# Sorted edges padded to pairs of tiles that share one source block number: 132 groups in place of 118

### What does this kernel compute?

```python
msg = xw[r] * norm[:, None]                          # gcn, twice
out = jax.ops.segment_sum(msg, c, num_segments=num_nodes)
...
msg = msg + jnp.where((edge_type == r)[:, None], x_src @ W[r], 0)   # rgcn, twice
agg = jax.ops.segment_sum(msg * norm[:, None], dst, num_segments=num_nodes)
...
x = node_attr[dst]                                   # tensor layer, twice
msg_s = jnp.einsum('ei,eij->ej', x, wa) * inv
out = _seg_mean(msg, src, N)
...
msg = jnp.einsum('eoi,ei->eo', weights, x[src])      # edge layer
out = out.at[dst].add(msg)
x = _layernorm(x + out, axis=-1)                     # after each block
```

### Which lines change?

A bucket is padded to whole pairs of tiles (256 edges) in place of single tiles, and a run to whole groups of four pairs. Both tiles of a pair then have the same source block, so that there are four source numbers for each group, each used for two tiles, and four are loaded in place of eight. The bound on the number of groups becomes 132. To make room in SBUF, the ring of cells and the block of filler share memory with `mixed`, and `hidden` is cut to the half that was used.

```diff
+PAIR = 2 * EP
+GP = G // 2
+SPAIRS = (EDGES + BUCKETS * (PAIR - 1)) // PAIR + WIN * (GP - 1)
+SGROUPS = 2 * -(-(SPAIRS // GP) // 2)
-SGROUPS = 2 * -(-((EDGES + BUCKETS * (EP - 1)) // EP + WIN * (G - 1)) // (2 * G))
...
-        cell = sb("cell", [EP, 2, G, CELL])
-        mixed = sb("mixed", [P, HI, EDGE_COLS])
+        mixed_flat = sb("mixed", [EP, HI * EDGE_COLS])
+        mixed = mixed_flat[0:P, :].rearrange("p (h c) -> p h c", h=HI)
+        cell = mixed_flat[:, 0:2 * G * CELL].rearrange("p (s g c) -> p s g c", s=2, g=G)
...
-        hidden = sb("hidden", [EP, 2, G * EP])
+        hidden = sb("hidden", [EP, 2, G // 2 * EP])
...
-        windows = sb("windows", [1, 2, EP * G], u16)
+        windows = sb("windows", [1, 2, SGROUPS * GP], u16)
...
             def source_values(i, s):
-                    windows[0:1, 0, group_of(2 * i + s)], engines=[mybir.EngineType.PE], ...
-                return values
+                    windows[0:1, 0, bass.ds((2 * i + s) * GP, GP)], engines=[mybir.EngineType.PE], ...
+                return [values[j // 2] for j in range(G)]
             def run_value(i, s):
-                    windows[0:1, 1, bass.ds((2 * i + s) * G, 1)], ...
+                    windows[0:1, 1, bass.ds((2 * i + s) * GP, 1)], ...
...
-            ts(x_t, bank(2)[:, 0:EP], float(EP - 1), 1.0 / EP, ALU.add, ALU.mult)
+            ts(x_t, bank(2)[:, 0:EP], float(PAIR - 1), 1.0 / PAIR, ALU.add, ALU.mult)
...
-            ts(run_pad, run, float(G - 1), 1.0 / G, ALU.add, ALU.mult)
+            ts(run_pad, run, float(GP - 1), 1.0 / GP, ALU.add, ALU.mult)
...
-            ts(first, first, float(EP), None, ALU.mult)
+            ts(first, first, float(PAIR), None, ALU.mult)
```

More of the change, by code:

```diff
@@ L162, in gnn_kernel @@
         tau_i = lo_wide[:, :, :].rearrange("p s c -> p (s c)").bitcast(i32)[:, 512:512 + G]
-        blank = sb("blank", [EP, 8, CELL])
+        blank = mixed_flat[:, 2 * G * CELL:2 * G * CELL + 8 * CELL].rearrange("p (q c) -> p q c", q=8)
         counted = scratch.bitcast(bf16)[:, 0:2 * G * C_ALL].rearrange("p (s g c) -> p s g c", s=2, g=G)
@@ L354, in _ @@
             sp.wait_ge(windows_out, 16)
-            sp.dma_start(windows[:, :, :], windows_of.unsqueeze(0)).then_inc(windows_in, 16)
+            sp.dma_start(windows[:, :, :], windows_of[:, 0:SGROUPS * GP].unsqueeze(0)).then_inc(windows_in, 16)
             for s in range(2):
@@ L772, in source_values @@
                 _, values = nc.values_load_multi_w_load_instructions(
-                    windows[0:1, 0, group_of(2 * i + s)], engines=[mybir.EngineType.PE], min_val=0, max_val=HI - 1,
+                    windows[0:1, 0, bass.ds((2 * i + s) * GP, GP)], engines=[mybir.EngineType.PE], min_val=0, max_val=HI - 1,
                     skip_runtime_bounds_check_because="the window numbers are made on the chip and clamped there")
-                return values
+                return [values[j // 2] for j in range(G)]
             def run_value(i, s):
                 _, values = nc.values_load_multi_w_load_instructions(
-                    windows[0:1, 1, bass.ds((2 * i + s) * G, 1)], engines=[mybir.EngineType.PE], min_val=0,
+                    windows[0:1, 1, bass.ds((2 * i + s) * GP, 1)], engines=[mybir.EngineType.PE], min_val=0,
                     max_val=WIN - 1,
@@ L1270, in _ @@
             tt(run_over, run_over, run_pad, ALU.subtract)
-            stt(run, run_over, float(G), run, ALU.mult, ALU.subtract)
+            stt(run, run_over, float(GP), run, ALU.mult, ALU.subtract)
             tt(by_run[:, :, HI - 1], by_run[:, :, HI - 1], run, ALU.add)
```

### What does the profiler show before the change?

One profiled execution on the slowest core, in us unless ns is written; L12 is line 12 of the kernel. 1 busy time (PEld: TensorE's weight loads), 2 busy tenths in 40 slices (PEclk: granted clock), 3 DMA queues, 4 the chain that ended last, 5 costly groups with the idle time before them and its releaser, 6 DMA issues. The chain is left out here.

```text
span 7312.8 us, 162460 instructions
## 1 busy us (share of the span) xinstructions
PE 5140.2 (70%) x43132; PEld 3425.8 (47%) x43133; DVE 5083.4 (70%) x8798; ACT 3276.3 (45%) x8343; POOL 2591.9 (35%) x3632
## 2 busy tenths in 40 slices
PE   4444445777666666677767777788878888867676
PEld 1222222444344444455545555555546666645555
DVE  8666665444688777555555555999989999965555
ACT  0433333333211111366656666555555555546665
POOL 1777776000133333111111111555544444411111
PEclk9667666888655555555555555777778888866666
DMA  4111112666544222111111111222211121112221
GB/s 186 49 47 48 49 48 69 207 208 207 157 123 123 79 62 63 36 42 40 41 32 42 40 41 40 60 63 63 63 53 55 55 56 57 55 30 44 45 44 38
DMA packets 482760, 522.83 MB, mean 71 GB/s; under 512 B 173289, under 2 KB 264551, under 8 KB 482728
## 3 DMA queue, kind: packets, MB, share of 16 engines
q1 hardware_dynamic: 425512, 418.85, 20.7%
q10 hardware_dynamic: 32128, 77.83, 3.1%
q0 software_dynamic: 25088, 25.74, 1.1%
HBM read 356.65 MB, written 165.58 MB: 71 GB/s over the span
## 5 line engine op out<-in xcount | busy, mean ns | idle before, releaser
L965 PE MATMUL ps<-parts,turned 128*128 x16992 | 1630.1, 258 | 382.0 <-issue 369.4
L630 ACT ACTIVATE od<-iota,lo_ring 128x128 bf16<-128x128 f32 x4720 | 1443.4, 388 | 885.1 <-PE ps L996 390.0
L965 PEld LDWEIGHTS ps<-parts,turned 128*128 128x128 bf16 x16992 | 1320.5, 112 | 870.3 <-issue 660.4
L552 POOL TENSOR_TENSOR rest<-message,pieces 128x128 f32<-128x128 f32 (+1 forms) x826 | 517.0, 626 | 2587.8 <-ACT pieces L705 2587.8
L996 PE MATMUL ps<-spr,od 128*128 128x240 bf16 x3776 | 818.1, 396 | 249.2 <-issue 183.5
L547 POOL TENSOR_TENSOR prod<-prod 128x640 f32<-128x640 f32 x472 | 690.0, 1462 | 853.6 <-DVE prod L1539 853.6
L515 POOL DMA_INDIRECT sorted_cells<-cell,row_at x784 | 823.5, 1050 | 398.4 <-issue 247.0
L1007 PE MATMUL ps<-wfc,hidden 49*128 49x320 f32 x3776 | 838.2, 568 | 79.8 <-DVE prod L1539 68.0
L1539 DVE TENSOR_TENSOR prod<-ps,chosen 128x640 f32<-128x640 f32 x944 | 733.6, 813 | 54.4 <-DVE tsum L1553 23.5
L1482 DVE TENSOR_TENSOR prod<-ps,region 128x1024 f32<-128x1024 f32 x236 | 288.9, 1224 | 663.2 <-PE ps L965 663.2
L705 ACT CAST pieces<-message 128x128 bf16<-128x128 f32 (+1 forms) x826 | 249.6, 302 | 1079.3 <-DVE message L1465 608.9
(11 more groups left out here) (242 smaller groups left out, 6586.4 us busy)
## 6 DMA issues: line engine op xcount, KB each, us to landing
turned<-turned_src SPq DMA_DIRECT2D x472, 256.0 KB, 2.7
lo_wide<-lo_rows SPq DMA_DIRECT2D x236, 256.0 KB, 4.0
turned<-turned_dst SPq DMA_DIRECT2D x236, 256.0 KB, 2.7
hidden_all<-prod ACTq DMA_DIRECT2D x118, 384.0 KB, 3.6
hidden<-hidden_all SPq DMA_DIRECT2D x472, 96.0 KB, 2.3
sorted_cells<-blank ACTq DMA_DIRECT2D x2, 15104.0 KB, 70.4
cell<-sorted_cells SPq DMA_DIRECT2D x118, 256.0 KB, 4.3
turned_dst<-turned SPq DMA_DIRECT2D x118, 256.0 KB, 4.4
```

The costliest lines, as they stand in the source:

```text
L552: T.tensor_tensor(rest[:, s, :, 0:width], message[:, s, :, 0:width], pieces[:, s, :, 0:width], ALU.subtract).then_inc(q.rest_ready, 1)
L630: last = A.activation(to[:, j, :], iota[:, 0:EP], ACT.Abs, bias=lo(j), scale=-1.0)
L965: last = M.matmul(o, lhs, view[:, part, bass.ds(of[j] * width, width)], start=part == 0, stop=part == PARTS - 1)
```

### What were the times without the change?

| what | us |
|---|---|
| median of 3 runs | 7317.0 (7310.99 to 7318.03) |
| the profiled execution's own time | 7315.66 |
| span of the profiled execution | 7312.8 |
| load and sort, 0 to 1238 | 1238 |
| preparation, 1238 to 1925 | 687 |
| gcn1, 1925 to 2435 | 510 |
| gcn2, 2475 to 2968 | 493 |
| rel1, 3012 to 3751 | 739 |
| rel2, 3806 to 4551 | 745 |
| ten1, 4582 to 5440 | 858 |
| ten2, 5475 to 6452 | 977 |
| edge, 6515 to 7300 | 785 |

### Faster or slower?

Change in run time: -3.2%.

The changed kernel took 7084.0 us (median of 4 runs, 7076.86 to 7087.77) where the kernel before took 7317.5 us (median of 4 runs, 7310.99 to 7324.41). The ratio is 0.968, with a 95% interval of 0.9663 to 0.9696: 3.2% faster. The prediction was 7980 us, slower by 9%.

A forecast was written before the change was run, and what follows sets the result against it. The prediction took the group count to lie on every stage's critical path, with 5794 us going by groups. It summed 7317 + 687 (padding) - 10 (filling and draining) - 15 (smaller loads) to about 7980 us, range 7890 to 8030 us.

The forecast's parts named there:

- the padding: All stages behind the sort: 132 groups in place of 118 add 687 us, less perhaps 10 us for filling and draining loops.
- The tensor passes: Scatters of ten1 and ten2: VectorE is busy 95% of the time, so loads are hidden and fewer save nothing.
- the size of the load: Gathers by source in five passes: four loads fewer save some 0.02 us per group, 15 us over 132 groups each.
- the address work: Address work behind TensorE's loads: no term in the sum, named only in the strongest way to no loss.
- strongest way to no loss: Every stage: loads and address work set TensorE's pace, groups 10.6% shorter, time near 7310 us; within 0.2% given 1%.

### Why was the prediction wrong?

**The main cause.** The change is a loss of 699 us and a gain of 922 us. With the padding alone, 132 groups and everything else as before, the kernel took 8005.9 us against 7307.4 us. Four numbers loaded and addresses shared took it from there to 7084.0 us. Of the 922 us, 913 us lie in the five passes that TensorE's instruction stream paced (gcn1 78, gcn2 138, rel1 223, rel2 225, edge 249 us). What paced them was not the array, but the register loads and the address instructions that stand between its matmuls. In the relational and edge passes the faster stream also came with a higher clock, without which part of the gain would be missing; see the clock, below.

**Right: the padding.** The prediction put 14 groups of 118 more at 687 us, less 10 us for what doesn't grow. It measured 699 us. The tensor passes, where VectorE sets the pace, grew by almost the full 11.9% in the changed kernel (ten1 from 874 to 969 us), and nothing about TensorE's loads helped there, as forecast: with eight numbers loaded again ten1 took 970 us, and only with sixteen did it grow (1111 us).

**Wrong: the size of the load.** The step that failed was "Seven loads more thus show about 0.04 us, and four loads fewer should save some 0.02 us per group, 15 us over five passes". It took the idle time ahead of a group of matmuls for the cost of the load there: 0.59 us ahead of the gather with eight registers, 0.55 us ahead of the scatter with one (a row that puts the end of this idle time down to ScalarE). But the idle time is only what is left of the load when TensorE has run out of work. The trace holds each load as an instruction of TensorE's sequencer, TENSOR_LOAD, though the timelines don't print it. In the kernel before, with one and with eight registers; in the changed kernel, with four; with sixteen loaded (count, then shortest, median and longest in ns):

```profile
L778 PEldq TENSOR_LOAD <-windows x944: 283/293/772, 1258.1 to 7300.3; - x189
L772 PEldq TENSOR_LOAD <-windows x826: 1917/1928/2328, 1948.5 to 7286.6; - x166
```

```profile
L776 PEldq TENSOR_LOAD <-windows x924: 982/994/1379, 2026.6 to 7050.6; - x185
```

```profile
L776 PEldq TENSOR_LOAD <-windows x924: 3783/3795/4472, 2030.2 to 8857.2; - x185
```

That is 0.29, 0.99, 1.93 and 3.80 us, or 0.23 us for each further register, so the change took 0.93 us off each load, not 0.02 us. How eight registers could leave only 0.59 us of idle time, a scatter of the kernel before and the load behind it show:

```profile
3899.51 1.78 PE L996 MATMUL ps<-spr,od 128*128 128x240 bf16 x8 [0.52 <-issue]
```

```profile
L772 PEldq TENSOR_LOAD <-windows x1: 1935/1935/1935, 3899.8 to 3899.8; - x1
```

The load began 0.3 us into the scatter and went on underneath; the gather began at 3901.89 us, right after its end. In time, loading four in place of eight was worth 571 us with an address for each tile (8005.9 to 7434.7 us), and 230 us where the addresses were shared already (7313.9 to 7084.0 us).

**Wrong: the address work was left out of the sum.** The sum had loads and groups only. Sharing a number also lets the second tile of a pair reuse the first one's address, which halves the address instructions (24 to 12 in a relational gather). With only the sharing added, the time went from 8005.9 to 7313.9 us where eight numbers are loaded, 692 us, and from 7434.7 to 7084.0 us where four are, 351 us. The relational gather of 24 matmuls went from 3.19 to 1.79 us with twelve address instructions fewer, about 0.12 us each (1.79 us at 2.4 GHz); the gcn2 gather of 8 from 1.10 to 0.66 us with four fewer, 0.11 us each. The prediction named this path as its strongest way to no loss, "the loads, and the address work behind them, set TensorE's pace throughout", and threw it out because of the 0.55 us gap ahead of a single load: the same misreading, since that load took 0.29 us.

**What the trace of the kernel before already showed.** Two stretches of its timeline of TensorE, in gcn2 and in edge:

```profile
2802.19 1.10 PE L959 MATMUL ps<-parts,turned 128*128 x8 [0.55 <-issue]
2803.79 1.78 PE L996 MATMUL ps<-spr,od 128*128 128x240 bf16 x8 [0.50 <-issue]
```

```profile
6706.56 3.18 PE L965 MATMUL ps<-parts,turned 128*128 x24 [1.99 <-issue]
6710.35 1.03 PE L991 MATMUL ps<-spr,od 128*128 128x80 bf16 x24 [0.62 <-issue]
```

A gather matmul took 138 ns in gcn2 with 48 columns (1.10 us / 8) and 132 ns in edge with 144 columns (3.18 us / 24). A pace that doesn't change when the columns triple isn't the array's. The 24 scatter matmuls of edge, which share one address, took 43 ns each (1.03 us / 24, at a granted clock of 1.00). Twelve address instructions fewer, at that difference of 0.09 us, are 1.1 us for each of the 396 groups of rel1, rel2 and edge, an estimate of some 420 us that the sum left out; it holds only where the clock is at its higher level. The loads of the same trace, 0.23 us for each register, give four registers in 660 groups of five passes, some 620 us if nothing hid them. Against 677 us for the padding, the two estimates together made a gain possible.

The Trainium skill's page "Perfetto Trace Analysis", in its section "Sequencer Loop", says that a sequencer pushes engine instructions into a queue and executes control instructions itself. The trace agrees: the load of 1.93 us ran while the eight matmuls issued before it took 1.78 us, and no matmul behind it started until it had ended.

**Why the two savings overlap.** Four registers fewer shorten a load by 0.93 us. With an address for each tile rel1 lost 0.87 us of this for each group (842 to 727 us over 132 groups), with shared addresses only 0.29 us (657 to 619 us). By then TensorE waited for the others. Here are all scatters of the gcn and relational passes, before and after, with their idle time in us:

```profile
L996 PE MATMUL ps<-spr,od 128*128 128x240 bf16 x3776 | 818.1, 396 | 249.2 <-issue 183.5 <-ACT od L633 53.7 <-DVE spr L1492 12.1
```

```profile
L1000 PE MATMUL ps<-spr,od 128*128 128x240 bf16 x4224 | 749.8, 341 | 442.2 <-DVE spr L1496 375.1 <-issue 64.8
```

Waits for VectorE's product went from 12 to 375 us; gcn2 has VectorE busy 92% of the time, and the relational passes ScalarE 83%. So 571 and 692 us, 1263 us in all, gave 922 us together.

**The clock as a rival.** The granted clock rose from 0.53 to 0.91 in the relational passes, and one could put the gain down to it. By itself the higher level brings nothing to a gather with an address for each tile. Two such gathers, with eight and with four numbers loaded, at 1.2 and at 2.4 GHz (from and to, us, TensorE's busy us, granted clock, DMA):

```profile
4301.14:4304.39 3.25, 3.25 (x24) 0.50 0.00 0
```

```profile
4045.12:4048.31 3.19, 3.18 (x24) 1.00 0.09 32
```

Nor does it shorten the way to the next gather with eight loaded, 2.38 us from the start of a scatter at 1.2 GHz (3901.89 - 3899.51, the kernel before) as at 2.4 GHz (with the padding alone). And gcn2 ran at a granted clock of 0.50 before and after and still fell from 496 to 415 us with more groups.

But once addresses are shared, the clock counts. Two relational gathers of the changed kernel:

```profile
3900.18:3902.95 2.77, 2.77 (x24) 0.50 0.00 0
3904.41:3906.22 1.81, 1.81 (x24) 1.00 0.39 120
```

So of the 1.4 us that a relational gather lost, sharing at 1.2 GHz brings some 0.45 us, and the other 0.95 us only come with the higher level, an estimate from these rows. In edge a shared gather at 1.2 GHz took 3.07 us (with sixteen loaded), hardly less than the 3.2 us with own addresses. The clock rose with the faster stream: 0.53 in rel1 with the padding alone, 0.75 with four numbers loaded but own addresses, 0.85 with shared addresses but eight loaded, and 0.91 over rel1 and rel2 with both changed. What the gain would be with the clock held, no run shows.

The Trainium skill's page "Advanced Engine Details and Errata" says in its section "Clock Domains" that TensorE's sequencer isn't behind the gate of its array. The traces agree: with addresses shared, loads of eight registers took 1.93 us in gcn2 at a granted clock of 0.50 and in edge at 0.97.

### What carries over to other kernels?

Before pricing an instruction that only the sequencer executes, look for its own record in the trace: register loads and address instructions stand there with their times, even where a timeline doesn't print them. Don't read the cost of a load from the idle time behind it, since the work ahead of it hides a part. Compare the pace of matmuls with different column counts as well: where the time per matmul stays the same, the instruction stream sets the pace, and what counts is the number of register loads and address instructions for each group. Where several matmuls can use one register address, sharing it may pay for a good deal of padding: here it, with the smaller load, paid for 11.9% more groups and left 3.2%.

### What did the runs show of the hardware?

A load of block numbers into TensorE's registers took 0.29 us for one, 0.99 us for four, 1.93 us for eight and 3.80 us for sixteen: 0.23 us for each further register. An address instruction ahead of a matmul has a record of 46 ns, and with one fewer a gather was 0.11 to 0.12 us shorter (gcn2 at 1.2 GHz, rel2 at 2.4 GHz). Loads go on while queued matmuls run, and their time didn't depend on the granted clock (1.93 us at 0.50 and at 0.97). A relational gather with an address for each matmul took 3.2 us at either level of the clock; with an address for two matmuls it took 2.77 us at 1.2 GHz and 1.81 us at 2.4 GHz.
